# A layer norm's two sums by ScalarE's accumulator instead of GpSimd's trees of additions

**Profiler page.** The page is one execution under the profiler, slowest core; times in us unless marked ns, Lnnn a source line. Parts: engine busy times, 40 slices in busy tenths (PEclk is TensorE's granted clock), DMA queues, the critical chain, the costliest instruction groups (busy, mean ns, idle before and its releaser), DMA issues.

```text
span 688.9 us, 16395 instructions
## 1 busy us (share of the span) xinstructions
PE 615.9 (89%) x5313; PEld 308.2 (45%) x5313; DVE 586.3 (85%) x1481; ACT 503.4 (73%) x1079; POOL 414.9 (60%) x931
## 2 busy tenths in 40 slices
PE   4688789988877898899999999999999999899994
PEld 3355556665544222223233232332323322589993
DVE  6886999998877988899999999999999994776552
ACT  3653777788655378888888888888888889755661
POOL 4411567667655743436676887887877862566553
PEclk9998999999999589999999999999999999999998
DMA  6564143335354121137120301203012010456510
GB/s 182 154 236 131 38 131 125 121 126 184 115 162 139 47 92 47 47 97 240 35 61 2 116 25 48 81 13 116 24 41 89 13 47 22 141 172 182 159 34 9
DMA packets 42899, 66.25 MB, mean 96 GB/s; under 512 B 7948, under 2 KB 36335, under 8 KB 39808
## 3 DMA queue, kind: packets, MB, share of 16 engines
q1 hardware_dynamic: 39232, 56.73, 27.8%
q0 software_dynamic: 3296, 8.41, 3.4%
q10 hardware_dynamic: 288, 0.07, 0.0%
HBM read 41.64 MB, written 22.26 MB: 93 GB/s over the span
## 4 chain that ended last, share of the span: by engine, by line
PE 53%; ACT 20%; DVE 11%; issue 6%; SPq 5%; POOL 3%; DMA 2%; ACTq 0%; POOLq 0%; DVEq 0%
PE bank L1118 12%; ACT arena L2082 10%; PE pair L1107 8%; PE bank L1079 7%; PE pair L1366 4%; DVE arena L1619 3%; DVE arena L1437 2%; PE bank L1129 2%; PE pair L1375 2%; PE bank L1375 2%; ACT arena L2051 2%; PE pair L1159 2%; PE bank L960 1%; PE pair L1079 1%; POOL arena L683 1%
## 5 line engine op out<-in xcount | busy, mean ns | idle before, releaser
L2082 ACT ACTIVATE arena<-pair 128x512 f32<-128x512 f32 x506 | 278.1, 603 | 52.6 <-PE pair L1107 50.6
L1619 DVE TENSOR_REDUCE arena<-bank 128x1 f32<-128x512 f32 x388 | 251.4, 682 | 10.1 <-PE bank L1079 7.1
L1107 PE MATMUL pair<-q_stack,k_stack 64*128 64x512 bf16 x506 | 158.1, 386 | 5.9 <-ACT arena L2082 5.1
L1079 PE MATMUL bank<-k_stack,q_stack 63*128 63x512 bf16 x388 | 136.6, 396 | 8.9 <-DVE arena L1619 4.8
L1118 PE MATMUL bank<-arena,values 128*9 128x512 f32 x1024 | 134.5, 597 | 1.6 <-ACT arena L2082 1.5
L1437 DVE TENSOR_TENSOR arena<-bank,cst 128x512 f32<-128x512 f32 x128 | 82.0, 682 | 16.5 <-PE bank L946 16.1
L1619 DVE TENSOR_REDUCE arena<-pair 128x1 f32<-128x512 f32 x124 | 84.3, 680 | 2.4 <-PE pair L1079 2.0
L748 POOL TENSOR_TENSOR arena<-arena 128x32 f32<-128x32 f32 (+6 forms) x312 | 68.4, 219 | 24.4
L1079 PEld LDWEIGHTS bank<-k_stack,q_stack 63*128 63x128 bf16 x388 | 33.1, 93 | 110.1 <-ACT arena L2087 24.8
L1107 PEld LDWEIGHTS pair<-q_stack,k_stack 64*128 64x128 bf16 x506 | 40.6, 93 | 47.4 <-ACT arena L2082 21.4
L1079 PE MATMUL pair<-k_stack,q_stack 63*128 63x512 bf16 x124 | 49.0, 395 | 0.5 <-ACT arena L2103 0.3
(11 more groups left out here) (318 smaller groups left out, 1222.1 us busy)
## 6 DMA issues: line engine op xcount, KB each, us to landing
softmax_parts<-arena SPq DMA_DIRECT2D x8, 768.0 KB, 4.1
q_stack<-softmax_parts SPq DMA_DIRECT2D x48, 128.0 KB
k_stack<-softmax_parts SPq DMA_DIRECT2D x48, 128.0 KB
linear_parts<-arena SPq DMA_DIRECT2D x7, 768.0 KB, 3.7
q_stack<-linear_parts SPq DMA_DIRECT2D x42, 128.0 KB
k_stack<-linear_parts SPq DMA_DIRECT2D x42, 128.0 KB
arena<-in_L_ffn_w_dram SPq DMA_DIRECT2D x16, 256.0 KB, 4.4
v_all<-token_rows SPq DMA_DIRECT2D x20, 192.5 KB, 2.8
```

The lines of the kernel that those rows point to most:

```text
L1079: pe.matmul(bank[:], qs[b % 2][rows, slot, qt * P:(qt + 1) * P], ks[b % 2][rows, slot, :], start=True, stop=True).then_inc(d_s_m, 1)
L1107: pe.matmul(score_bank(s)[:], ks[u][rows, 2 * g + x, kt * P:(kt + 1) * P], qs[u][rows, 2 * g + x, :], start=True, stop=True).then_inc(d_s_ ...
L1619: dve.reduce_max(mx[:, m % 2, col:col + 1], bank[:], AX).then_inc(d_s_mr, 1)
L2082: act.activation(pt[:, kt % 2, x, half, :], score_bank(s)[:], ACT.Exp, scale=SCALE).then_inc(d_s_e, 1)
```

**Timings so far.**

| | before |
|---|---|
| time, median of 3 runs | 689.78 us (689.75 to 690.06) |
| profiled execution: its own time, and its span | 690.73 us, 688.9 us |
| busy: TensorE, VectorE, ScalarE, GpSimd | 615.9, 586.3, 503.4, 414.9 us |
| chain that ended last, by engine | PE 53%, ACT 20%, DVE 11%, issue 6%, SPq 5%, POOL 3%, DMA 2% |

**Computes.**

```python
x = x + _msa(_layernorm(x, ln1_w, ln1_b), w_qkv, w_proj)
x = x + _moe_mlp(_layernorm(x, ln2_w, ln2_b), gate_w, gate_b, w1, w2)

def _layernorm(x, w, b):
    m = jnp.mean(x, axis=-1, keepdims=True)
    v = jnp.mean(jnp.square(x - m), axis=-1, keepdims=True)
    return (x - m) * jax.lax.rsqrt(v + EPS) * w + b
```

**Patch.** ScalarE makes, for each of tiles 0 to 23, a sum of the row (a copy whose accumulator is kept) and then the sum of (row sum - 128 x)^2, which is 128^2 times the sum of the squared distances from the mean. GpSimd derives the negated mean and the reciprocal root from these, and writes the row in one instruction with two operations. Buffers and semaphores are adjusted; `c_s_st[0]` and the like, which nothing used, are dropped.

```diff
-                def total(src):
-                    w = D // 2
-                    while w:
-                        done(pool.tensor_tensor(half[:, 0:w], src[:, 0:w], src[:, w:2 * w], ALU.add))
-                        after()
-                        src, w = half, w // 2
...
                 def rows_of(f):
-                    y = h[:, f, 0:D]
-                    pool.wait_ge(d_s_fh, f + 1)
+                    y, u = h[:, f, 0:D], f % 2
                     wait(pool, d_s_xn, f)
                     wait(pool, d_s_xy, f)
-                    total(y)
-                    done(pool.tensor_scalar(nm[:], half[:, 0:1], -1.0 / D, None, ALU.mult))
-                    after()
-                    done(pool.tensor_scalar(cen[:], y, nm[:], None, ALU.add))
-                    after()
-                    done(pool.tensor_tensor(sq[:], cen[:], cen[:], ALU.mult))
-                    after()
-                    total(sq)
-                    done(pool.tensor_scalar(ve[:], half[:, 0:1], 1.0 / D, LN_EPS, ALU.mult, ALU.add))
+                    pool.wait_ge(d_s_su, f + 1)
+                    done(pool.tensor_scalar(nm[:], row_su[:, u:u + 1], -1.0 / D, None, ALU.mult))
+                    pool.wait_ge(d_s_sq, f + 1)
+                    done(pool.tensor_scalar(ve[:], row_sq[:, u:u + 1], 1.0 / D ** 3, LN_EPS, ALU.mult, ALU.add))
                     after()
                     done(pool.tensor_tensor(rs[:], ve[:], k.halfneg[:, 0:1], ALU.pow))
                     after()
...
-                    pool.tensor_scalar(row_slot(f)[:, 0:D], cen[:], rs[:], None, ALU.mult).then_inc(d_s_xn, 1)
+                    pool.tensor_scalar(row_slot(f)[:, 0:D], y, nm[:], rs[:], ALU.add, ALU.mult).then_inc(d_s_xn, 1)
                     row_rest(f)
...
+                def row_sum(f):
+                    act.wait_ge(d_s_fh, f + 1)
+                    wait(act, d_s_su, f)
+                    wait(act, d_s_xn, f - 1)
+                    act.activation(seen[:, 0], h[:, f, 0:D], ACT.Copy, accum_out=row_su[:, f % 2:f % 2 + 1]
+                                   ).then_inc(d_s_su, 1)
+
+                def row_squares(f):
+
+                    act.wait_ge(d_s_su, f + 1)
+                    wait(act, d_s_sq, f)
+                    act.activation(seen[:, 1], h[:, f, 0:D], ACT.Square, bias=row_su[:, f % 2:f % 2 + 1], scale=-float(D),
+                                   accum_out=row_sq[:, f % 2:f % 2 + 1]).then_inc(d_s_sq, 1)
...
                             probs(n, kt, i)
                             if n < G:
                                 late_piece(n, kt, i)
+                            if i == 1 and kt == 0 and G < n <= LAST + G:
+                                row_sum(n - G - 1)
                             if i == 2 and kt == 0 and n:
                                 d_numerators_out(n - 1)
+                            if i == 3 and kt == 0 and G < n <= LAST + G:
+                                row_squares(n - G - 1)
```

More of the change, by code:

```diff
@@ L321, in program @@
         gatew, shift = d([NE]), d([P])
-        half, cen, sq, gy = d([D]), d([D]), d([D]), d([D])
+        seen, gy = d([2, D]), d([D])
+        row_su, row_sq = d([2]), d([2])
         nm, ve, rs = d([1]), d([1]), d([1])
@@ L359, in program @@
         s_y, s_yc = sem_early("b_projected"), sem_early("b_projected_out")
-        c_s_st = [sem_early(f"c_stats{m}") for m in range(3)]
-        c_s_mv = [sem_early(f"c_means{m}") for m in range(3)]
+        c_s_st = [None] + [sem_early(f"c_stats{m}") for m in range(1, 3)]
+        c_s_mv = [None] + [sem_early(f"c_means{m}") for m in range(1, 3)]
         c_s_ve = [sem_early(f"c_variances{m}") for m in range(3)]
         c_s_rs = [sem_early(f"c_rstd{m}") for m in range(3)]
-        c_s_nm = [sem_early(f"c_mean_turned{m}") for m in range(3)]
-        c_s_nb = [sem_early(f"c_shift{m}") for m in range(3)]
+        c_s_nm = [None] + [sem_early(f"c_mean_turned{m}") for m in range(1, 3)]
+        c_s_nb = [None] + [sem_early(f"c_shift{m}") for m in range(1, 3)]
         c_s_n = [sem_early(f"c_normed{m}") for m in range(3)]
@@ L412, in program @@
         d_s_pl, d_s_xn, d_s_xy = sem("d_pool_step"), sem("d_last_normed"), sem("d_rows_ready")
+        d_s_su, d_s_sq = sem("d_row_sums"), sem("d_row_squares")
         d_s_st, d_s_mv, d_s_ve = sem("d_end_stats"), sem("d_end_means"), sem("d_end_variances")
```

**After the run.** The edit cost 1.2% of the run time.

The kernel after takes 697.43 us (median of 4 runs, 697.25 to 699.23) against 689.76 us of the kernel before in the same comparison (688.19 to 690.06): ratio 1.0117, 95% interval 1.0095 to 1.014. It is slower by 7.7 us.

What follows compares the result with a forecast made beforehand. The prediction put the cost on ScalarE's place in the chain to TensorE's scores, in attention steps of 10.59 us with VectorE busy for 10.48. It expected 24 x 0.25 = 6 us more, 695.8 us, range 690 to 701.

Steps and rivals of the forecast that it cites:

- GpSimd was off the path: Softmax attention, tiles 0 to 23: GpSimd, busy 8.16 of 10.59 us per step, is not in the chain; relief brings nothing.
- ScalarE would still fit on average: Attention step: two added activations of about 0.4 us each raise ScalarE's load from 9.31 to about 10.1 of 10.59 us.
- the sum pushes the chain of the fourth exponential and the next scores: Attention step: the sum, ahead of the third exponential, delays the fourth and TensorE's next scores by about 0.4 us.
- the squares are mostly absorbed: Attention step: squares come behind the fourth exponential; the exponential after them frees a bank needed 1.5 us later, hiding most.
- VectorE's queue of filled banks takes a part back: Attention step: VectorE has 0.1 us idle; its queue of up to three filled banks recovers part of TensorE's delay.
- 24 steps at 0.25 us: Whole attention, row tiles 0 to 23: each step grows by 0.25 us, 6 us in all.

**Why the prediction was right in direction, and where its sizes were off.**

The main cause of the 7.7 us: ScalarE's sum and squares were put where its queue was the path that TensorE, and behind it VectorE, waited for. With both left out of ScalarE the kernel took 690.5 us (ratio to the kernel before 1.0001); with both kept but placed one quarter of a step later, in ScalarE's gaps, 689.3 us; where the change puts them, 697.4 us.

- That GpSimd was off the path, so that its relief brings nothing: right. It lost 3.3 us of work per step of 10.59 us, and with the two activations left out the step stayed at 10.59 us.
- That ScalarE would still fit on average (10.1 of 10.59 us busy was foreseen): right as far as it goes, and no comfort. It was busy for 9.97 us of a step that had become 11.02 us, while with the work moved it was busy for 9.86 us of a step of 10.59. An average of free time says nothing of a burst in it.
- That the sum pushes the chain of the fourth exponential and the next scores by about 0.4 us: the place was right, the size too high. It holds ScalarE for 0.29 us there (548.34 to 548.63 in the chain of waits), and with the sum alone on ScalarE the ordinary step grew by 0.28 us, to 10.87. The kernel then took 695.9 us.
- That the squares are mostly absorbed, since the exponential behind them frees a bank needed only 1.5 us later: this step failed. That bank is in fact needed 1.5 us after the exponential's start, 0.9 us after its end (553.0, 553.6 and 554.48 us in the kernel before), but it was the wrong thing to look at. Two exponentials further ScalarE copies the maxima, and TensorE's next block for the maxima waits for this copy; there was about 0.24 us of slack (in the kernel before the copy is done at 554.18 us and TensorE starts at 554.47, behind the product with the values; less the 0.05 us from one to the other that the chain shows). The squares alone delay the copy by 0.39 us: it starts 2.31 us after that of the numerators (544.88 to 547.19) in place of 1.92 (552.01 to 553.93). Alone they cost 0.15 us per step, and the kernel with them alone took 692.7 us. With both activations this copy is what decides: it comes 0.29 + 0.39 us later, less 0.24 of slack, which is 0.44, and the step grew by 0.42 to 0.43 us.
- That VectorE's queue of filled banks takes a part back: wrong for the ordinary step. Its reductions leave 0.1 us per step free, so what it loses once (0.45 us of standing still) it can't make up; 18 steps grew by the full 0.42 to 0.43 us. Only in the five steps in which VectorE chooses the experts was the delay hidden: 11.18 to 11.35 us before and 11.30 to 11.32 after. There VectorE's work sets the length: in the kernel with both activations moved these steps took 11.17 to 11.18 us, and in the kernel after a copy among VectorE's small operations took 0.14 us more (298 in place of 161 ns), which is all that these steps are longer than there. This was read from the traces and not tried by itself.
- The sum: 24 steps at 0.25 us were forecast, 6 us. In the profiled executions it was 18 at 0.43 us, 0.29 and 0.13 us in the first step and the last, which hold one activation each, and 0.12 us in the five with the choice together: 8.2 us, where the medians are 7.7 us apart. The cost of a step was mis-sized by the squares (put at nearly nothing, 0.15 us) and by what VectorE was trusted to take back; the too high price of the sum (0.4 in place of 0.28 us) made up for a part of it. That the forecast came within 1.6 us of the 697.4 measured, inside its range of 690 to 701, owes something to luck: these errors had opposite signs.

**What to carry to other kernels.**

Before moving work to an engine that is less than full, look for where in the step that engine has its gaps and which of its instructions others wait for; follow each inserted instruction not only to the next one but to every instruction behind it that another engine waits for, up to the engine's next gap. The same 0.7 us of work cost 0.43 us per step in one place and nothing a quarter of a step later. Taking work from an engine that no one waits for gained nothing here, much as it was: 104.5 us of GpSimd's work went, and the time grew by 7.7 us.

**What the runs showed of the hardware that was not expected.**

An activation of 128x128 with an accumulator shows as two instructions, here 312 ns and 203 ns for the sum, 428 and 228 ns for the squares with a bias of one value per row. Their spans overlap each other and their neighbours: the next exponential starts 0.29 us after the sum and 0.39 us after the squares (548.23 to 548.52, and 549.95 to 550.34 us in the order of time of the kernel after). What they take from the queue is read from these starts, not from the sum of the durations. In ScalarE's gaps, in the kernel with both moved, the same two pairs show as 292 and 185 ns, and 392 and 191 ns.

Some of VectorE's small operations on SBUF took 0.14 to 0.2 us more beside an operation of GpSimd on 128x128 elements. In the kernel with both activations left out, one step with the choice of experts, in order of time:

```profile
486.35 0.45 POOL L749 TENSOR_TENSOR arena<-h_all,gb_all 128x128 f32<-128x128 f32 x1
...
486.46 0.39 DVE L1644 TENSOR_TENSOR d_equal<-d_equal,cst 128x32 f32<-128x32 f32 x1
```

The same VectorE operation among the groups of VectorE, 320 to 560 us, in this kernel:

```profile
L1644 DVE TENSOR_TENSOR d_equal<-d_equal,cst 128x32 f32<-128x32 f32 x5 | 1.9, 383 | 0.0
```

and in the kernel with both activations moved:

```profile
L1645 DVE TENSOR_TENSOR d_equal<-d_equal,cst 128x32 f32<-128x32 f32 x5 | 0.9, 181 | 0.0
```

In the kernel after it was a copy, which takes 161 ns in the kernel with both moved:

```profile
L1658 DVE COPY d_onehot<-d_counts 128x8 f32<-128x8 f32 x5 | 1.5, 298 | 0.0
```

The steps with the choice took 11.38 to 11.44 us with both activations left out and 11.17 to 11.18 with both moved: five times 0.25 us. The medians of these two kernels are 1.2 us apart as well (690.5 and 689.3), but their intervals overlap, and their profiled executions differ the other way (spans of 688.0 and 688.6 us), so that the times alone do not show it. With the sum alone on ScalarE two other operations of the choice were the slow ones (360 and 426 ns, against 207 and 229 with both moved), 0.35 us together, and its steps with the choice took 11.52 to 11.54 us, 0.35 us more than with both moved. The reductions of 128x512 from PSUM kept their 0.68 us in all kernels. The Trainium skill, page "SBUF — State Buffer", section "SBUF: two separate sides", says that VectorE and GpSimd share one pair of ports under an exclusive lock held for a whole instruction, and that a VectorE operation with two SBUF inputs takes it only against a GpSimd operation that reads SBUF. The traces agree for GpSimd's 128x128 operations: the one of VectorE at 486.46 us has two SBUF inputs, runs beside GpSimd's multiplication of two SBUF tensors, ends at 486.85 us, just behind it (486.80), and takes 383 in place of 181 ns. They do not show it for every instruction of GpSimd: with the squares alone on ScalarE, a VectorE operation with two SBUF inputs (404.88 to 405.09 us) lay wholly inside GpSimd's reciprocal root of one column (404.73 to 405.30 us) and took its usual 0.21 us. So a change on GpSimd moves in time what VectorE collides with, also where GpSimd itself is never waited for. That this collision makes the whole difference between the steps with the choice fits the sums above, but was not tried by itself.
